# Buffers, loop order and eviction engine in four stages of a transformer-layer kernel

**Profiler page.** How to read it: one execution, slowest core, us unless ns; L and a number is a source line. 1 busy time by engine, 2 the same in 40 slices (tenths; PEclk the granted TensorE clock), 3 DMA queues, 4 the chain that set the end, 5 groups by cost and what they waited for, 6 DMA issues and landing times.

```text
span 7775.9 us, 51261 instructions; the slowest of 8 cores (7677.3 to 7775.9 us)
## 1 busy us (share of the span) xinstructions
PE 4296.0 (55%) x18473; PEld 1861.6 (24%) x18816; DVE 2474.8 (32%) x2347; ACT 1854.0 (24%) x1667; POOL 778.7 (10%) x590
## 2 busy tenths in 40 slices
PE   1146555544447787888667459821001017595966
PEld 1122222211112222333223124300000003242323
DVE  5511111144443000344344400146565660101011
ACT  1112333333335565111111120023433330000000
POOL 0000000000111000011222100022222320000000
PEclk9998777767768888899888779855555558797777
DMA  2211122256673000666577742122322217676565
GB/s 73 59 54 38 57 65 66 63 216 240 184 239 117 22 21 21 203 219 223 159 216 219 236 150 57 39 76 65 97 65 73 89 43 167 179 147 173 118 172 137
DMA packets 380352, 944.37 MB, mean 121 GB/s; under 512 B 49860, under 2 KB 279364, under 8 KB 347332
## 3 DMA queue, kind: packets, MB, share of 16 engines
q1 hardware_dynamic: 315528, 706.16, 31.5%
q0 software_dynamic: 64576, 234.92, 10.0%
HBM read 706.13 MB, written 234.88 MB: 121 GB/s over the span
## 4 chain that ended last, share of the span: by engine, by line
PE 46%; DMA 21%; DVE 16%; ACT 8%; issue 4%; DVEq 2%; ACTq 2%; SPq 1%; POOLq 0%; POOL 0%
PE pM L1329 12%; PE pF L920 8%; PE pO L998 6%; DMA wstg<-wkvq 4%; DMA w1b<-w1t_sc 3%; PE pA L676 3%; PE pB L676 3%; DVE ab L1131 2%; DMA w2b<-w2t_sc 2%; DMA qbuf<-q_sc 2%; DMA h_sc<-hsil 2%; PE pAV L800 2%; PE pA L558 2%; PE pB L558 2%; DMA w1t_sc<-tern 2%
## 5 line engine op out<-in xcount | busy, mean ns | idle before, releaser
L920 PE MATMUL pF<-w1b,xq1b 128*128 128x512 bf16 x4014 | 936.6, 394 | 303.1 <-DMA w1b<-w1t_sc 222.0
L1329 PE MATMUL pM<-x2q,w2b 128*128 128x512 bf16 x4008 | 963.2, 402 | 62.9 <-DMA w2b<-w2t_sc 57.1
L1191 PE MATMUL pT<-identb,xqt 128*128 128x128 bf16 x1024 | 130.1, 299 | 1185.3 <-DVE xqt L1177 1157.4
L790 ACT ACTIVATE Pp<-pS 128x1024 bf16<-128x1024 f32 x544 | 550.6, 1023 | 717.7 <-PE pS L774 636.9
L920 PEld LDWEIGHTS pF<-w1b,xq1b 128*128 128x128 bf16 x4096 | 410.2, 101 | 830.5 <-issue 387.0
L1329 PEld LDWEIGHTS pM<-x2q,w2b 128*128 128x128 bf16 x4096 | 416.3, 102 | 584.1 <-issue 285.0
L998 PE MATMUL pO<-woutb,abuf 128*128 128x512 bf16 x2007 | 441.9, 380 | 168.6 <-DMA abuf<-at_sc 166.2
L769 PE MATMUL pS<-qbuf,k_fm 128*128 128x512 bf16 x525 | 231.3, 441 | 456.6 <-DMA qbuf<-q_sc 253.4
L938 ACT ACTIVATE hsil<-htmp 128x512 f32<-128x512 f32 x256 | 161.2, 630 | 1069.3 <-DVE htmp L931 1067.0
L676 PE MATMUL pA<-xn_fm,wres 128*128 128x512 bf16 x1004 | 235.0, 391 | 323.2 <-ACT wres L659 322.0
L931 DVE SCALAR_TENSOR_TENSOR htmp<-pF,c1c,b1bc 128x512 f32<-128x512 f32 x256 | 190.8, 750 | 639.0 <-PE pF L920 475.4
(11 more groups left out here) (180 smaller groups left out, 5523.9 us busy)
## 6 DMA issues: line engine op xcount, KB each, us to landing
wch<-w1T SPq DMA_DIRECT2D x32, 4096.0 KB
wch<-w2T SPq DMA_DIRECT2D x128, 1024.0 KB
h_sc<-hsil POOLq DMA_DIRECT2D x256, 256.0 KB, 4.1
hbF<-h_sc SPq DMA_DIRECT2D x16, 4096.0 KB
wstg<-wkvq SPq DMA_DIRECT2D x96, 512.0 KB
w1t_sc<-tern POOLq DMA_DIRECT2D x16, 2048.0 KB, 24.1
w1b<-w1t_sc SPq DMA_DIRECT2D x16, 2048.0 KB
w2t_sc<-tern POOLq DMA_DIRECT2D x64, 512.0 KB, 8.9
```

Of the source, the lines that this page charges most:

```text
L790: ev_e = b.do("scalar", lambda s, par=par: s.activation(Pp[par][:], pS[par][:], AF.Exp, scale=SC_ATT), mark="ac")
L920: ins = t.matmul(ps[:], xq1b[:, dc * T + qt * 128: dc * T + (qt + 1) * 128], wb_[:, dc * 512:(dc + 1) * 512], start=(dc == 0), stop=(dc == ...
L1191: ins = t.transpose(pt[:, jj * 128:(jj + 1) * 128], xq[:, oc * 128:(oc + 1) * 128], identb[:])
L1329: ins = t.matmul(ps[:], wb2_[:, oc * 128:(oc + 1) * 128], x2q[:, oc * 512:(oc + 1) * 512], start=(oc == 0), stop=(oc == NOC - 1))
```

**Timings so far.**

| what | value |
|---|---|
| time, median of 2 runs | 7822.63 us (7777.4 to 7867.86) |
| time of the profiled execution | 7777.4 us |
| its span, slowest core | 7775.9 us |
| spans of the other seven cores | 7677.3 to 7748.3 us |
| mean granted TensorE clock of that core | 0.774 of full speed |
| busy: TensorE matmul / VectorE / ScalarE / GpSimd | 55% / 32% / 24% / 10% of the span |
| chain that ended last, by engine | PE 46%, DMA 21%, DVE 16%, ACT 8% |
| of it, the wait for the chunks of P1 and P2 | 4% of the span |
| P4: first to last matmul on the chain | 4557 to 4999 us |
| F2: from one token tile to the next | 81.5 us (5552.9 to 5634.4 us) |

**Task.**

```python
xn = layernorm(x)                                   # x: 2048 x 2048
# attention: 32 query heads, 8 key/value heads, head size 128, causal
z = xn @ W_in.T                                     # the v, k and q columns are used
q, k = rope(q), rope(k)
attn = softmax(mask(q @ k.T / sqrt(128)))
s = (attn @ v) @ W_out.T                            # 4096 -> 2048
# feed-forward with quantised activations and ternary weights
h = gelu(silu(act_quant(rms_norm(xn)) @ weight_quant(w1).T + b1))   # 2048 -> 8192
h = layer_norm(h) * ln_g + ln_b
g = silu(act_quant(rms_norm(h)) @ weight_quant(w2).T + b2)          # 8192 -> 2048
y = x + s * g
```

**Patch.** In P2 the staging buffer becomes two. In P3 the buffer of the exponential's results becomes three. In P4 the loop over the four column blocks goes inside the loop over the 32 heads, the accumulators take all of PSUM (two times 2048 columns), and one instruction evicts a whole token tile. In F2 the eviction of the transposes moves from VectorE to ScalarE.

```diff
-        wstg2 = e2(nc.sbuf_tensor("wstg2", [128, 1024], F32))
+        wstg2 = [e2(nc.sbuf_tensor(f"wstg2{j}", [128, 1024],
+                                   F32)) for j in range(2)]
...
             for dc in range(ND):
-                b.wait("sync", stg_free)
-                ev_w = b.dma("sync", wstg2[:],
+                sb2 = wstg2[dc % 2]
+                b.wait("sync", stg_free[dc % 2] if isinstance(stg_free, list)
+                       else stg_free)
+                ev_w = b.dma("sync", sb2[:],
                              wkvq_h[dc * 128:(dc + 1) * 128,
                                     2048 + qr * 1024:2048 + (qr + 1) * 1024])
                 b.waits("scalar", [ev_w, last_pe_qr])
...
-                stg_free = ev_c
+                if not isinstance(stg_free, list):
+                    stg_free = [None, None]
+                stg_free[dc % 2] = ev_c
...
         Pp = [e3(nc.sbuf_tensor(f"Pp{j}", [128, 1024], BF16))
-              for j in range(2)]
+              for j in range(3)]
...
-                    b.waits("scalar", [src_ev, pe_z.get(g - 2)])
-                    ev_e = b.do("scalar", lambda s, par=par: s.activation(
-                        Pp[par][:], pS[par][:], AF.Exp, scale=SC_ATT),
-                        mark="ac")
+                    b.waits("scalar", [src_ev, pe_z.get(g - 3)])
+                    ev_e = b.do("scalar", lambda s, par=par, pp=pp:
+                                s.activation(Pp[pp][:], pS[par][:], AF.Exp,
+                                             scale=SC_ATT), mark="ac")
...
-        pO = [p4_ps.enter_context(nc.psum_tensor(f"pO{j}", [128, 512], F32))
-              for j in range(2)]
+        pO = [p4_ps.enter_context(nc.psum_tensor(f"pO{j}", [128, 2048],
+                                                 F32)) for j in range(2)]
...
-            for dpb in range(4):
-                ps = pO[dpb % 2]
-                b.waits("tensor", [ev_a, cast_done, ev_ev4[dpb % 2]])
-
-                def mmo(t, dpb=dpb, ps=ps, ab=ab):
-                    ins = None
-                    for h in range(32):
+            par4 = qt % 2
+            b.waits("tensor", [ev_a, cast_done, ev_ev4[par4]])
+
+            def mmo(t, ab=ab, par4=par4):
+                ins = None
+                for h in range(32):
+                    for dpb in range(4):
                         ins = t.matmul(
-                            ps[:],
+                            pO[par4][:, dpb * 512:(dpb + 1) * 512],
...
-                ev_e = b.do("vector", lambda v, ps=ps, dpb=dpb, ss=ss:
-                            v.tensor_copy(ss[:, dpb * 512:(dpb + 1) * 512],
-                                          ps[:]), mark="dv")
+            ev_e = b.do("vector", lambda v, ss=ss, par4=par4:
+                        v.tensor_copy(ss[:], pO[par4][:]), mark="dv")
...
-                b.wait("vector", ev_t)
-
-                def evx(v, grp=grp, pt=pt, xq=xq):
+                b.wait("scalar", ev_t)
+
+                def evx(sc, grp=grp, pt=pt, xq=xq):
                     dst = xq[:].rearrange("p (oc t) -> p oc t", oc=NOC)[
                         :, grp * 4:(grp + 1) * 4, :]
-                    return v.tensor_copy(dst, pt[:].rearrange(
+                    return sc.copy(dst, pt[:].rearrange(
                         "p (j t) -> p j t", j=4))
-                last_ev = b.do("vector", evx, mark="dv")
+                last_ev = b.do("scalar", evx, mark="ac")
```

More of the change, by code:

```diff
@@ L658, in build_nc @@
                 b.waits("scalar", [ev_w, last_pe_qr])
-                ev_c = b.do("scalar", lambda s, dc=dc: s.copy(
-                    wres2[:, dc * 1024:(dc + 1) * 1024], wstg2[:]),
+                ev_c = b.do("scalar", lambda s, dc=dc, sb2=sb2: s.copy(
+                    wres2[:, dc * 1024:(dc + 1) * 1024], sb2[:]),
                     mark="ac")
-                stg_free = ev_c
+                if not isinstance(stg_free, list):
+                    stg_free = [None, None]
+                stg_free[dc % 2] = ev_c
                 cast_evs.append(ev_c)
@@ L764, in emit_smm @@
                     par = g % 2
+                    pp = g % 3
                     b.waits("tensor", [ev_q, exp_evs.get(g - 2), ev_evac])
@@ L796, in emit_av @@
                 def emit_av(kt, g, kvh0=kvh0, kvh1=kvh1, qt=qt):
-                    par = g % 2
+                    pp = g % 3
                     b.wait("tensor", exp_evs[g])
-                    b.do("tensor", lambda t, kt=kt, par=par:
+                    b.do("tensor", lambda t, kt=kt, pp=pp:
                          t.matmul(pAV[:, 0:512],
@@ L802, in emit_av @@
                                        (kvh0 * 16 + kt + 1) * 128],
-                                  Pp[par][:, 0:512], start=(kt == 0),
+                                  Pp[pp][:, 0:512], start=(kt == 0),
                                   stop=(kt == qt)))
-                    b.do("tensor", lambda t, kt=kt, par=par:
+                    b.do("tensor", lambda t, kt=kt, pp=pp:
                          t.matmul(pAV[:, 512:1024],
@@ L808, in emit_av @@
                                        (kvh1 * 16 + kt + 1) * 128],
-                                  Pp[par][:, 512:1024], start=(kt == 0),
+                                  Pp[pp][:, 512:1024], start=(kt == 0),
                                   stop=(kt == qt)))
-                    b.do("tensor", lambda t, kt=kt, par=par:
+                    b.do("tensor", lambda t, kt=kt, pp=pp:
                          t.matmul(pZ[:, 0:512], ones_bf[:],
-                                  Pp[par][:, 0:512], start=(kt == 0),
+                                  Pp[pp][:, 0:512], start=(kt == 0),
                                   stop=(kt == qt)))
                     pe_z[g] = b.do(
-                        "tensor", lambda t, kt=kt, par=par:
+                        "tensor", lambda t, kt=kt, pp=pp:
                         t.matmul(pZ[:, 512:1024], ones_bf[:],
-                                 Pp[par][:, 512:1024], start=(kt == 0),
+                                 Pp[pp][:, 512:1024], start=(kt == 0),
                                  stop=(kt == qt)), mark="pe")
@@ L989, in build_nc @@
             b.wait("vector", s_free[qt % 2])
-            last_mm = None
-            for dpb in range(4):
-                ps = pO[dpb % 2]
-                b.waits("tensor", [ev_a, cast_done, ev_ev4[dpb % 2]])
-                def mmo(t, dpb=dpb, ps=ps, ab=ab):
-                    ins = None
-                    for h in range(32):
+            par4 = qt % 2
[4 more added lines that the diff above has]
+                    for dpb in range(4):
                         ins = t.matmul(
-                            ps[:],
+                            pO[par4][:, dpb * 512:(dpb + 1) * 512],
                             ab[:, (h // 4) * 512 + (h % 4) * 128:
@@ L1004, in mmo @@
                             start=(h == 0), stop=(h == 31))
[L1005 to L1008, removed]
-                ev_e = b.do("vector", lambda v, ps=ps, dpb=dpb, ss=ss:
-                            v.tensor_copy(ss[:, dpb * 512:(dpb + 1) * 512],
-                                          ps[:]), mark="dv")
[L1012 to L1015, removed]
+                return ins
+            ev_mm = b.do("tensor", mmo, mark="pe")
+            a_free[qt % 2] = ev_mm
+            b.wait("vector", ev_mm)
+            ev_e = b.do("vector", lambda v, ss=ss, par4=par4:
+                        v.tensor_copy(ss[:], pO[par4][:]), mark="dv")
+            ev_ev4[par4] = ev_e
+            b.wait("gpsimd", ev_e)
             s_free[qt % 2] = b.dma("gpsimd", s_sc[qt], ss[:])
```

**Estimate beforehand.** Four stages, each with its own limit, chiefly chunk transfers in the query projection: -132 + 2 + 26 - 3 = -107 us, giving 7716 us from 7822.6 or 7670 from 7777.4. Predicted 7700 us, 7630 to 7770 in 8 cases of 10.

**Outcome.** Change in run time: -1.6%.

The changed kernel took 0.9839 of the time before (95% interval 0.9778 to 0.9900), which from 7822.6 us is 7697 us (7649 to 7744). Unless another core is named, the profiles are read on cores 4 to 7, which are such a die in both (the profiled execution of after took 7815.24 us, its span is 7813.5 us).

The account below looks back on a forecast made before the run.

Parts of the forecast that it names:

- Query weights: Query projection: a second staging buffer turns 4.82 us a chunk into 2.80 us, saving 33 us a quarter, 132 us in all.
- Evictions on ScalarE: Second feed-forward stage: evicting transposes on ScalarE costs 0.2 us more a pair, +26 us, less 3 us for saved handovers.
- Third probability buffer: Attention: it should bring nothing, because the exponential's idle time ends on the score matmul (636.9 us).
- Output projection: Output projection: the new loop order keeps the number of matmuls; only the last eviction is longer, +2 us.
- The way to a slower kernel: Query loads gain nothing with eight cores loading, ScalarE's evictions add about 95 us: 7920 us; over 2% slower: 0.02.

**Why the prediction was right, and which of its terms were off.**

The forecast added one large gain and one smaller loss to -107 us. That is 7716 us from the median of two executions and 7670 us from the profiled one; 7700 us was put between them. The ratio 0.9839 gives 7697 us, and in the profiles cores 4 to 7, all at a granted clock of 0.775 or more, lost 120.5 us. That forecast and measurement lie 3 us apart is partly luck: the interval of the measurement is 95 us wide, and the two executions that gave the starting point differ by 90 us. The sum of the changes was 13 us short of what these cores lost.

The main cause is the second staging buffer of the query projection. With it alone, dies whose four cores all had a granted clock of 0.775 or more took 7530 us against 7662 us before on the same chip, -132 us, and that stage took 645.9 instead of 782.7 us; with everything but it, they took 7675 us, +13 us. The two add up to -119 us, the change as a whole to -120.5 us.

- **Query weights: right in mechanism and size.** The forecast took the cadence of a stage that already had two buffers (2.80 us a chunk) against 4.82 us with one, plus one more chunk ready at each quarter's start: 33 us a quarter, -132 us. A quarter's casts took 41.0 instead of 74.3 us, 33.3 us less, TensorE's wait for them fell from 320.4 to 190.1 us on core 6, and the stage from 782.7 to 648.0 us. Two small errors of the price cancel: 4.82 us is a mean over all 64 casts, of which four, the first of each quarter, waited for no chunk, and the other gaps were 4.95 us (+2 us a quarter); and the gap of 1.0 us between the two ready chunks was left out and the others were 2.86 us (-2 us). With one buffer a cycle of 4.94 us is 1.04 us of cast, 1.10 us until the first packet, 2.39 us of packets and 0.41 us until the next cast; packets flow only 48% of the time. With two they flow nearly all the time, at 192 instead of 110 GB/s. The Trainium skill, DMA: Bandwidth & Descriptors, section "Anatomy of one DMA — SWDGE (gpsimd) path", has a DMA cost about 2.0 us that do not depend on bytes, plus the bytes at 436 GB/s, so an estimate of 3.2 us for 512 KB. The trace agrees that much of the wait is not data, but with other numbers: 1.10 + 0.41 = 1.51 us without packets and 2.39 us with them, on the queue of another engine and with eight cores loading.
- **Evictions on ScalarE: right in mechanism, too large in size.** The forecast added 0.2 us to a pair of transposed groups, 26 us in all, and took off a handover of 0.2 us a tile, 3 us, together +23 us. The pair grew by 0.147 us, from 1.26 to 1.41 us, and the handover fell by 0.15 us: 8 x 0.147 - 0.15 = 1.03 us a tile, and 1.04 us were measured from tile to tile, +17 us in all. The term that was mis-sized is ScalarE's time for 512 columns, taken as 0.63 us from a Silu that reads SBUF: the copy from PSUM took 0.586 us, against 0.424 us on VectorE. The Trainium skill, VectorE: DVE Perf Modes, section "The TRN2 errata — SBUF-src ops pay a fixed extra latency per instruction", gives ScalarE 172 cycles from PSUM and 224 from SBUF, plus the columns over a speed-up factor, at 1.2 GHz; with a factor of 1 that is an estimate of 0.57 and 0.61 us. The traces agree within 3%.
- **Third probability buffer: right, nothing.** The forecast was that the exponential waits for its scores, and that these stand in TensorE's program behind the older buffer's last reader, so that the buffer is free before it is asked for. Added alone, the buffer gave a ratio of 0.9989 (0.9912 to 1.0065), and the exponential still waited for the scores (631.4 us of 717.8).
- **Output projection: right.** The forecast was +2 us, for a longer last eviction. Its matmuls take 380 ns in either loop order and the eviction at the end 2.29 instead of 0.69 us; from the first matmul to that end it is 446.9 instead of 445.4 us.
- **The way to a slower kernel did not come.** It needed loads that gain nothing when eight cores load at once; the mean time from cast to cast fell on every core, from 4.92 to 4.98 us before to 2.70 to 2.76 us after.

Open is why half of a chunk's rows, which shortened the packets' time by 0.91 us, shortened the cycle of the single buffer by 0.17 us only, and what holds the cadence of two buffers at 2.77 us; the main cause does not hang on either.

**What to carry to other kernels.**

Price a second buffer by a cycle cut into its parts: cast, issue, data, landing. Here two buffers halved the cycle where packets moved in 1.48 of 4.79 us (to 2.36 us), and fell 0.3 us short of half where they moved in 2.39 of 4.96 us (to 2.77 us); half of the cycle is thus the least to expect, and a row of another stage that already has two buffers was the better estimate (2.80 us). A further buffer is worth nothing where the row's wait ends on something else. Where two engines alternate, moving an operation to an idle engine costs about the difference of their durations for that very operand (PSUM or SBUF), every time: 0.147 us a pair here, for a difference of 0.162 us.

**What was not expected.**

- Halving the bytes of a load by halving its rows hardly shortened it: 4.79 against 4.96 us from cast to cast with one buffer, 2.36 against 2.77 us with two.
- With two buffers and half of each chunk, the casts came in turns of about 1.6 and 3.3 us, though each buffer's own cycle stayed at about 4.85 us: a mean cadence says nothing of an even flow.
